# State space stage: dt summed on TensorE, 512-column matmuls, and 3 of 16 dbu products on GpSimd

### Which function is being tuned?

```python
dt = softplus(einsum("bkrl,kdr->bkdl", dts, dt_projs_weight) + bias)
def step(h, inp):
    dtt, ut, bt, ct = inp
    dA = exp(dtt[..., None] * A)
    h = h * dA + (dtt * ut)[..., None] * bt[:, :, None, :]
    y = einsum('bkdn,bkn->bkd', h, ct)
    return h, y
```

### What does the change do?

- dt = relu(z) + log w + (1 - w) + exp(-|z|) is now summed by TensorE: four matmuls with a 128 x 128 unit matrix, for each half of 512 columns, into the bank pz, and ScalarE copies it to spR. The three GpSimd instructions go.
- The pieces of `z_piece` and of `sums` are 512 columns wide instead of 256. The sum of a pair of units stands in one step instead of two.
- Units 4, 9 and 14 of every 16 get their dbu from GpSimd, as dtu_wide x b, 4 units ahead. dtu_wide holds 8 rows of dtu, each repeated 16 times by a DMA from a copy of dtu in DRAM. TensorE makes no dtu broadcast for these units and waits for no dbu of them. dbu gets a fourth buffer.

```diff
+POOL_AT = (4, 9, 14)
+LEAD = 4
...
+        def dt_jobs(h, first):
+            return [(tuple(first + 6 * half + n for n in (0, 1, 3, 5)), ("dt", h, half)) for half in range(2)]
...
+            [job for h in range(HALVES) for job in dt_jobs(h + 1, 2 * HU * h + 3) + z_jobs(h + 2, 2 * HU * h + 26)]
...
-            return (2 * p + 5, 2 * p + 6) if p % (UNITS // 2) == 0 else (2 * p + 4, 2 * p + 5)
+            return 2 * p + 5 if p % (UNITS // 2) == 0 else 2 * p + 4
...
+            def group_dtu(prep, pair):
+                sp.wait_ge(dtu_done, prep + 1)
+                sp.dma_start(dtu_copy[pair], spE[:]).then_inc(dtu_stored, DMA)
+                for part in range(PARTS):
+                    for half in range(2):
+                        group_dma(spE, prep, pair, half, part, 2 + half, dtu_loaded)
+                    if part == 1:
+                        sp.wait_ge(dtu_stored, (prep + 1) * DMA)
+            def widen(b, u):
+                _, pair, ki, _, s, cg = unit(u)
+                if not (isinstance(b, int) and b * BU + u == POOL_AT[0]):
+                    sp.wait_ge(pool_dbu_done, b * POOL_UNITS + pool_before(u))
+                r0 = ki * BLK + cg * GROUP + s * D8
+                sp.dma_start(dtu_wide[:],
+                             dtu_copy[pair, r0:r0 + D8, :].unsqueeze(0).to_broadcast([NS, D8, L])).then_inc(wide_loaded, DMA)
...
             def body(b, has_next):
                 for h in range(HALVES):
+                    widen(b, h * HU + POOL_AT[1])
...
+                        group_dt(prep, 1 - pair)
+                    widen(b, h * HU + POOL_AT[2])
+                        group_dtu(prep, 1 - pair)
+                        if h < HALVES - 1:
+                            widen(b, (h + 1) * HU + POOL_AT[0])
...
+                elif kind == "dt":
+                    if n == 0:
+                        pe.wait_ge(sp_w1, b * HALVES + job[1] + 1)
+                        pe.wait_ge(sp_ln, b * HALVES + job[1] + 1)
+                    mm = nc.tensor.matmul(bank[:, :], same[:], (spR, spL, spW, spE)[n][:, cols], start=(n == 0), stop=(n == 3))
...
-                        last = nc.tensor.matmul(py[32 * g:32 * g + 32, q * (HALF // 2):(q + 1) * (HALF // 2)], ssum[:, s, :], v,
-                                                start=False, stop=(q == 1 and p % (UNITS // 2) == UNITS // 2 - 1))
+                        last = nc.tensor.matmul(py[32 * g:32 * g + 32, :], ssum[:, s, :], v,
+                                                start=False, stop=(p % (UNITS // 2) == UNITS // 2 - 1))
...
-                    pe.wait_ge(dbu_done, ONE + img * BU + u + 2)
+                    if not on_pool(u + 1):
+                        pe.wait_ge(dbu_done, ONE + img * DVE_UNITS + dve_before(u + 1) + 1)
                     broadcast_dt(*((img, u + 1) if u + 1 < BU else (img + 1, 0)))
-                if u + 2 < BU or has_next:
-                    broadcast_dtu(*((img, u + 2) if u + 2 < BU else (img + 1, u + 2 - BU)))
+                following = u + 3 if on_pool(u + 2) else u + 2
+                if not on_pool(u + 1) and (following < BU or has_next):
+                    broadcast_dtu(*((img, following) if following < BU else (img + 1, following - BU)))
...
             def step(img, u, has_next, b, v):
                 times_c(img, u)
+                if on_pool(u + LEAD):
+                    pool_scan_input(img, u + LEAD)
                 h, at_u = divmod(u, HU)
-                    if at_u == AT_REST:
-                        log1p_rest(prep)
-                    elif at_u == AT_LOGSUM:
-                        log1p_sum(prep)
-                    elif at_u == AT_SUM:
-                        dt_sum(prep)
-                    elif at_u == AT_U:
-                        times_u(prep, (h + 1) % 2, img * NBLK + (h + 1) // 2)
+                if at_u == AT_U and (h + 1 < HALVES or has_next):
+                    times_u(img * HALVES + h + 1, (h + 1) % 2, img * NBLK + (h + 1) // 2)
```

More of the change, by code:

```diff
@@ L49, in unit, with on_pool, pool_before, dve_before @@
     return blk, pair, ki, 2 * ki + pair, s, cg
-def ssm_phase(nc, io, xy):
+def on_pool(u):
+    return u % HU in POOL_AT
+def pool_before(u):
+    return u // HU * len(POOL_AT) + sum(at < u % HU for at in POOL_AT)
+def dve_before(u):
+    return u - pool_before(u)
+def ssm_phase(nc, io, xy, dtu_copy):
     with ExitStack() as ctx:
@@ L92, in ssm_phase @@
         grp = [sb(f"grp{p}", [128, PARTS, HALF]) for p in range(2)]
-        dbu = [sb(f"dbu{i}", [128, L]) for i in range(3)]
+        dbu = [sb(f"dbu{i}", [128, L]) for i in range(LEAD)]
+        dtu_wide = sb("dtu_wide", [128, L])
         hst = [sb(f"hst{i}", [128, L]) for i in range(NH_ST)]
@@ L120, in bc_jobs @@
         def bc_jobs(nb, k, *slots):
-            return [(slot, ("bc", nb, k, *divmod(n, 2))) for n, slot in enumerate(slots, 4 - len(slots))]
+            return [((slot, slot + 1), ("bc", nb, k, *divmod(n, 2))) for n, slot in enumerate(slots)]
         def z_jobs(h, first):
-            return [(first, ("z", h, 0)), (first + 4, ("z", h, 1))]
+            return [((first,), ("z", h, 0)), ((first + 2,), ("z", h, 1))]
+        def dt_jobs(h, first):
+            return [(tuple(first + 6 * half + n for n in (0, 1, 3, 5)), ("dt", h, half)) for half in range(2)]
         SLOT_JOBS = sorted(
[L129 to L134, removed]
+            [job for h in range(HALVES) for job in dt_jobs(h + 1, 2 * HU * h + 3) + z_jobs(h + 2, 2 * HU * h + 26)]
+            + bc_jobs(0, 1, 1, 15, 17, 19) + bc_jobs(0, 3, 21, 23, 29, 33)
+            + [((143, 144), ("dts", 1, 0)), ((145, 146), ("dts", 1, 1))]
+            + bc_jobs(1, 0, 147, 149, 151, 157) + bc_jobs(1, 2, 175, 177, 179, 181))
+        FIRST_JOBS = ([("dts", 0, 0), ("dts", 0, 1), ("z", 0, 0), ("z", 0, 1)]
+                      + [("bc", 0, 0, j, half) for j in range(2) for half in range(2)] + [("dt", 0, 0), ("dt", 0, 1)]
+                      + [("bc", 0, 2, j, half) for j in range(2) for half in range(2)] + [("z", 1, 0), ("z", 1, 1)])
         FIRST_BANKS = (pz, py)
@@ L138, in pieces, with sum_step @@
         def pieces(job):
-            return [(0, q) for q in range(2)] if job[0] == "z" else [(i, q) for q in range(2) for i in range(2)]
+            return {"z": 1, "dt": 4}.get(job[0], 2)
         def ahead(job):
-            return job[0] != "z" and job[1] == 1 or job[0] == "z" and job[1] >= HALVES
-        def sum_steps(p):
-            return (2 * p + 5, 2 * p + 6) if p % (UNITS // 2) == 0 else (2 * p + 4, 2 * p + 5)
+            return job[1] >= HALVES if job[0] in ("z", "dt") else job[1] == 1
+        def sum_step(p):
+            return 2 * p + 5 if p % (UNITS // 2) == 0 else 2 * p + 4
         def prep_at(img, u, at, has_next):
@@ L201, in load_u, with group_dma @@
                     sp.dma_start(udup[i * BLK:(i + 1) * BLK, :], src).then_inc(u_loaded, DMA)
[L203 to L213, removed]
+            def group_dma(t, prep, pair, half, part, q, loaded):
+                sp.dma_start(grp[pair][q * GROUP:(q + 1) * GROUP, part, :],
+                             t[part * GROUP:(part + 1) * GROUP, half * HALF:(half + 1) * HALF]).then_inc(loaded, DMA)
@@ new lines, in group_dt @@
+            def group_dt(prep, pair):
+                sp.wait_ge(dt_done, (prep + 1) * 2)
+                for part in range(PARTS):
+                    for half in range(2):
+                        group_dma(spR, prep, pair, half, part, half, dt_loaded)
+            def group_dtu(prep, pair):
+                sp.wait_ge(dtu_done, prep + 1)
+                sp.dma_start(dtu_copy[pair], spE[:]).then_inc(dtu_stored, DMA)
+                for part in range(PARTS):
+                    for half in range(2):
+                        group_dma(spE, prep, pair, half, part, 2 + half, dtu_loaded)
+                    if part == 1:
+                        sp.wait_ge(dtu_stored, (prep + 1) * DMA)
@@ L219, in body @@
+            group_dtu(0, 0)
+            widen(0, POOL_AT[0])
             def body(b, has_next):
                 for h in range(HALVES):
-                    if h == HALVES - 1 and not has_next:
-                        break
                     blk, pair = divmod(h, 2)
-                    if pair == 1:
+                    more = h < HALVES - 1 or has_next
+                    prep = b * HALVES + h + 1
+                    widen(b, h * HU + POOL_AT[1])
+                    if pair == 1 and more:
@@ L260, in _, with x_cols @@
             group_variances(0, 0, 1)
-            pe.wait_ge(s_w, 18 * DMA)
+            pe.wait_ge(s_w, 19 * DMA)
             pe.wait_ge(s_xn, 2)
-            def x_cols(i, b, k, part):
+            def x_cols(i, b, k, half):
                 v = xy[i][:, bass.ds(b * L, L)]
                 if k % 2 == 0:
-                    return v[:, part * (HALF // 2):(part + 1) * (HALF // 2)]
-                return rows(v)[:, part * (WW // 4):(part + 1) * (WW // 4), :]
+                    return v[:, half * HALF:(half + 1) * HALF]
```

(92 more changed lines are left out.)

90 lines of the change are left out of this document (39 added, 51 removed).

### What does the profiler show before the change?

How to read it: one execution, slowest core, us unless ns; L and a number is a source line. 1 busy time by engine, 2 the same in 40 slices (tenths; PEclk the granted TensorE clock), 3 DMA queues, 4 the chain that set the end, 5 groups by cost and what they waited for, 6 DMA issues and landing times. The chain is left out here.

```text
span 2617.1 us, 30246 instructions
## 1 busy us (share of the span) xinstructions
PE 2247.3 (86%) x11010; PEld 884.1 (34%) x11010; DVE 1706.4 (65%) x1328; ACT 1013.6 (39%) x1155; POOL 1171.6 (45%) x499
## 2 busy tenths in 40 slices
PE   7986789867898678986757889999988899999998
PEld 3321222211222113221111245445431455555554
DVE  4699999999999999999997644554543311111111
ACT  2344454454444544444434344444432311212111
POOL 0588887888888888888883010000001200000000
PEclk9999999999999999998899699999985999999999
DMA  3101011010110101101002142322403011010100
GB/s 87 25 17 25 20 38 26 17 25 17 37 31 17 25 17 33 33 17 25 17 17 66 44 95 57 81 65 57 107 14 101 11 52 48 25 48 24 46 26 12
DMA packets 46397, 101.08 MB, mean 39 GB/s; under 512 B 14312, under 2 KB 15272, under 8 KB 45864
## 3 DMA queue, kind: packets, MB, share of 16 engines
q1 hardware_dynamic: 46248, 99.16, 14.9%
HBM read 32.99 MB, written 9.50 MB: 16 GB/s over the span
## 5 line engine op out<-in xcount | busy, mean ns | idle before, releaser
L664 POOL TENSOR_TENSOR hc<-hst,bc 128x1024 f32<-128x1024 f32 x384 | 902.8, 2360 | 244.0 <-DVE hst L612 214.8
L612 DVE TENSOR_TENSOR_SCAN hst<-pda,dbu 128x1024 f32<-128x1024 f32 x384 | 875.0, 2279 | 12.3 <-DVE dbu L603 10.3
L312 PE MATMUL pda<-grp,sel 32*128 32x512 f32 x1536 | 457.7, 672 | 276.9 <-DVE dbu L603 276.0
L476 ACT ACTIVATE pda<-pda,a_neg 128x1024 f32<-128x1024 f32 x384 | 417.5, 1087 | 587.8 <-PE pda L312 587.4
L603 DVE TENSOR_TENSOR dbu<-pdtu,bc 128x1024 f32<-128x1024 f32 x384 | 461.6, 1202 | 56.3 <-PE pdtu L323 55.0
L323 PE MATMUL pdtu<-grp,sel 32*128 32x512 f32 x1536 | 458.0, 674 | 0.0
L349 PE MATMUL py<-hc,ssum 128*32 128x256 f32 x3072 | 344.4, 521 | 3.3 <-POOL hc L664 3.0
L1627 DVE SCALAR_TENSOR_TENSOR termA<-pA,b,gA 128x1024 f32<-128x1024 f32 x16 | 20.6, 1285 | 462.7 <-PE pB L1492 450.6
L312 PEld LDWEIGHTS pda<-grp,sel 32*128 32x128 f32 x1536 | 120.8, 191 | 539.3 <-DVE dbu L603 480.0
L1534 ACT ACTIVATE hid<-ph,b 128x1024 f32<-128x1024 f32 x96 | 107.0, 1115 | 450.9 <-PE ph L1476 450.9
L298 PE MATMUL pz<-xy,wbc 128*128 (+1 forms) x480 | 228.7, 565 | 0.0
(11 more groups left out here) (203 smaller groups left out, 2381.3 us busy)
## 6 DMA issues: line engine op xcount, KB each, us to landing
grp<-spR SPq DMA_DIRECT2D x192, 64.0 KB, 2.0
grp<-spE SPq DMA_DIRECT2D x192, 64.0 KB, 2.0
stack<-hi SPq DMA_DIRECT2D x64, 128.0 KB, 2.4
stack<-lo SPq DMA_DIRECT2D x64, 128.0 KB, 2.4
gA<-gates_scratch SPq DMA_DIRECT2D x16, 512.0 KB, 4.3
udup<-xy SPq DMA_DIRECT2D x24, 256.0 KB, 3.6
stack<-hb SPq DMA_DIRECT2D x32, 128.0 KB, 2.4
stack<-lb SPq DMA_DIRECT2D x32, 128.0 KB, 2.4
```

What stands on the lines that cost most here:

```text
L312: last = nc.tensor.matmul(pda[u % 2][:, half * HALF:(half + 1) * HALF], sel[r:r + GROUP, 2 * s + half, :], grp[pair][r:r + GROUP, 2 * ki + ...
L476: nc.scalar.activation(pda[u % 2][:], pda[u % 2][:], ACT.Exp, scale=a_neg[:, g:g + 1]).then_inc(decay_done, 1)
L612: nc.vector.tensor_tensor_scan(o(hst[u % NH_ST]), o(pda[u % 2]), o(dbu[u % 3]), 0.0, ALU.mult, ALU.add).then_inc(scan_done, 1)
L664: nc.gpsimd.tensor_tensor(hc[u % N_HC][:], hst[u % NH_ST][:], bc[:, k, 1, :], ALU.mult).then_inc(hc_done, 1)
```

### What were the times without the change?

| | before |
|---|---|
| time, median of three | 2626.14 us |
| profiled execution: its time, its span | 2618.86 us, 2617.1 us |
| TensorE busy over the span | 2247.3 us (86%) |
| VectorE busy | 1706.4 us (65%) |
| ScalarE busy | 1013.6 us (39%) |
| GpSimd busy | 1171.6 us (45%) |
| scan, L612, VectorE | 384 x 2279 ns |
| dbu, L603, VectorE | 384 x 1202 ns |
| hc, L664, GpSimd | 384 x 2360 ns |
| sums, L349, TensorE | 3072 instructions, 344.4 us busy |

### Faster or slower?

New time over old: 1.031, so slower.

The changed kernel takes 2713.81 us (median of four runs, 2698.73 to 2717.56) against 2628.67 us before it: ratio 1.031, 95% interval 1.0266 to 1.0355. It is 3.1% slower, where 2580 us was forecast.

A forecast was written before the change was run, and what follows sets the result against it. The prediction took VectorE to bound the state space stage: -80 us for dbu products leaving it, +15 for late scans, +15 for GpSimd, +5 for TensorE's lumps, sum -45, so 2581 us; it predicted 2580 us, range 2548 to 2618 us.

The forecast's parts named there:

- VectorE sets the time of the whole stage: State space stage: VectorE sets the time, 3.31 us a unit in its steady stretch, with TensorE idle 1.05 us of that.
- the price of TensorE's changed work: TensorE in the stage: unit-matrix products offset by cheaper sums, net nothing, but work in lumps before the broadcasts: +5 us.
- The prediction's strongest rival: dt broadcast of short units delayed, GpSimd waiting for repeated dtu; 4.5 us lost in each of 24 halves, 2653 us; slower 0.06.
- the 80 us of the dbu products: VectorE in the stage: 72 dbu products leave it, each 1.11 us of the chain, together -80 us.
- the forecast's own +15 and +15 us: Stage: +15 us for 72 scans starting late before GpSimd's dbu units, +15 us for GpSimd's fullness and the repeated dtu.
- the sums were to give back 150 to 230 us of TensorE: TensorE's sums: eight 512-column instructions need about as long for two units as eight of 256 for one, saving 0.4 to 0.6 us a unit.
- The unit-matrix products were put at 181 us of TensorE: TensorE's dt sum: 24 x 8 products, each two instructions of 0.47 us, 181 us.
- forecast to start 0.2 us late: VectorE scan before a unit with GpSimd's dbu: no dbu to hide behind, some 0.2 us late, 72 times: +15 us.
- full but not the limit: GpSimd in the stage: 46.8 us of work in 16 units of 49.6 us, 94% full, three scan buffers of slack; +15 us.

### Why was the prediction wrong?

The main cause of the slowdown is the packing of TensorE's b, c and dts matmuls into neighbouring slots. A unit has two slots for such filler work; before the change it held one 512-column piece's worth of it (as two pieces of 256 columns), after it two 512-column pieces. With only the 512-column matmuls and the new slots the kernel took 2704.2 us (before: 2629.6); with the same matmuls in the old slots it took 2620.1 us. That is 84 us (90 us by the ratios to the kernel before), as much as the whole slowdown of 80 to 85 us. The packed and the spread kernel differ in nothing but these slots and those of the z matmuls, which moved by one; that packing costs the same in the changed kernel isn't shown by a run of its own, since there the dt products fill the slots into which the pieces would be spread. But the stretch is the same: the six units 7 to 12 of the second image (counted from 0) took 22.1 us before, 29.9 us with the new slots alone and 31.2 us after. The second cost is the unit-matrix products that sum dt on TensorE: in the changed kernel, leaving out three of the four gave back 63 us, yet the first 16 units of an image still took 69.5 us, where they took 59.9 us before. The costs don't simply add, so no run gives each its share of the changed kernel's loss.

The prediction point by point:

- It said that VectorE sets the time of the whole stage, at 3.31 us a unit, with TensorE idle 1.05 us in each. That was read from a quiet unit and an average over 300 us. An image is six halves of 16 units. In half 1 of the second image TensorE was busy 57.8 of 60.2 us before the change, and for all of the 22.1 us of those six units; the other images are alike. There nothing that is taken from VectorE helps, and all that delays TensorE counts.
- The step that failed is the price of TensorE's changed work: "net nothing, but the work is now in lumps before the broadcasts: +5 us". The packing alone measured 84 us, and TensorE's net work wasn't nothing: its busy time over the span rose from 2247.3 to 2432.6 us. The traces show TensorE's matmuls in the order of the program, so the broadcasts of each unit stand behind what lies in its slots. A 512-column piece of b or c with x transposed takes 1.9 us; two in a unit, with 1.07 us of broadcasts and 0.5 us of sums, make 5.4 us where VectorE needs 3.3. And the slots of units 1 to 7 of the half, from which the pieces were taken, gave nothing back: with them empty units 0 to 7 took 25.7 us, with the pieces in them 25.6. In half 5 the packing also made TensorE wait 0.67 and 0.75 us at a time for ScalarE to empty the one bank, but such waits add up to only 5.2 us of the stage.
- The prediction's strongest rival was close: products and double sums that delay the broadcasts, with 2653 us, and a chance of 0.06 for any slowdown. It had the right wait, but it didn't name the b and c pieces, and it put 4.5 us on every half, where the loss lies in halves 1, 5 and 6 (+12.8, +5.0 and +4.3 us). Its 24 x 4.5 = 108 us less the 80 us of the dbu products give 2654 us; the forecast's own +15 and +15 us are left out of it.
- Mis-sized: the sums were to give back 150 to 230 us of TensorE, since eight 512-column instructions would take about as long as eight of 256 columns. They take 2.07 us where hc is read transposed and 1.06 us where it is read in order; the 256-column ones took 1.05 to 1.21 and 0.64 us. So their time went by the columns, not by the number of instructions. TensorE's busy time for sums fell from 344.4 to 312.6 us, by 32.
- The unit-matrix products were put at 181 us of TensorE. Their four groups were busy 190 us (53.1 + 46.1 + 46.1 + 45.1) from 100 to 1300 us of the span, for 82 of the 96 instructions of each, so about 223 us in all. That they cost nothing net was wrong: with three of four left out the kernel took 2650.5 us instead of 2713.8, and with all of them added to the 512-column kernel with packed slots 2730.2 instead of 2704.2. These two differences, 63 and 26 us, aren't of the same thing: the first was taken with three dbu products of 16 on GpSimd, so with shorter units on VectorE, and in the second three GpSimd instructions of a half leave as the products come. Which of these makes the gap isn't shown.
- dbu products on GpSimd were to give 80 us and cost 30. They gave 16 us (2730.2 with all dbu on VectorE, 2713.8 with three of 16 on GpSimd). In half 4, where TensorE has slack, they gave 55.0 - 52.2 = 2.8 of the 3.3 us that leave VectorE; in half 1 they gave nothing, 70.5 to 72.7 us. The scan ahead of each such unit was forecast to start 0.2 us late (the rows that this was read from give 607.69 - 607.56 = 0.13). That was met at unit 8 and exceeded elsewhere. The timeline after shows the scans of units 8 and 13; before the second, 2.00 us of sums stand in front of the dt broadcast:

```profile
637.44 2.29 DVE L664 TENSOR_TENSOR_SCAN hst<-pda,dbu 128x1024 f32<-128x1024 f32 x1 [0.23 <-ACT pda L533]
...
649.62 2.00 PE L404 MATMUL py<-hc,ssum 128*32 128x512 f32 x8
...
651.55 0.70 PE L369 MATMUL pda<-grp,sel 32*128 32x512 f32 x2
...
653.84 2.29 DVE L664 TENSOR_TENSOR_SCAN hst<-pda,dbu 128x1024 f32<-128x1024 f32 x1 [0.65 <-ACT pda L533]
```

- GpSimd was rightly called full but not the limit: its own wait for scans grew from 214.8 to 352.0 us.
- Not foreseen: between the two profiled executions, 17 us after the last scan, told of below.

The measured sum, by differences of medians when the parts are added in this order: 512 columns in the old slots -10 us, new slots +84, dt on TensorE +26, dbu on GpSimd -16, together +84 us. In another order the terms would differ, as the 63 us of the products show.

### What carries over to other kernels?

A stage average hides the stretch that counts: cut the stage by its own unit of work and look for pieces in which another engine is already full, before work is moved to that engine. On an engine that works in order, extra work has to be spread so that each step's sum stays under the step of the engine that sets the time; the same 512-column matmuls made this kernel 2.9% slower or 0.5% faster by their slots alone. Here half as many matmuls of twice the width saved 32 of 344 us, so take the price of the wider instruction from a trace of the same access pattern.

### What did the runs show of the hardware?

**Reading x or hc transposed costs TensorE nearly double.** At a granted clock of 1.00 a pair of fp32 instructions with 512 columns of x took 1.12 us read in order and 1.96 us with a step of 32 elements; eight 512-column instructions of the sums took 1.06 and 2.07 us. The timeline of the kernel after, sums of both kinds:

```profile
473.82 1.06 PE L404 MATMUL py<-hc,ssum 128*32 128x512 f32 x8
...
629.50 2.07 PE L404 MATMUL py<-hc,ssum 128*32 128x512 f32 x8
```

The Trainium skill, Advanced Engine Details and Errata, section SBUF Cachelines, says that there is a penalty when every access falls into another 16-byte line. These traces agree, with 1.96 us against 1.12 us; a step of 32 fp32 elements is 128 bytes.

**Wider sums lowered the granted clock, in the stage and behind it.** With nothing changed but the sums at 512 columns, a pair of units in one step, the granted clock over the span fell from 0.954 to 0.911; over all executions it was 0.938 to 0.951 in the 19 of the kernel before beside it and 0.905 to 0.920 in the 10 with wider sums. The part behind the last scan, whose instructions are the same, took 1234.2 us instead of 1218.3, though the execution profiled before is one of the fastest. Five other kernels with wider sums show the same (1233.3 to 1235.7 us), the one with dt on GpSimd and three dbu there less (1224.2 us). Its first stretch in windows, before:

```profile
1398.80:1417.00 18.20, 12.33 (x48) 3.25 (x40) 7.21 (x11) 4.63 (x8) 4.62 (x2) 0.91 0.45 116
1417.00:1500.00 83.00, 67.82 (x139) 18.16 (x140) 53.43 (x62) 34.51 (x45) 2.80 (x2) 0.71 0.21 61
```

and with the sums alone at 512 columns:

```profile
1405.50:1523.70 118.20, 96.79 (x173) 24.27 (x165) 61.75 (x73) 39.16 (x53) 7.39 (x4) 0.62 0.20 61
```

A clock of 0.62 over the first 118 us, where it was 0.91 and 0.71 over the first 101 us: TensorE spent more of that time at 1.2 GHz and less at 2.4 GHz. In halves 3 and 4 of the stage TensorE was busy 33.8 and 37.1 us of some 54 before and 38.5 and 38.6 us with the wider sums, where the clock fell from 0.96 and 0.97 to 0.79 and 0.83. A lower clock lengthens the busy time by itself, so these figures don't tell cause from effect. Why the wider sums end at the lower clock stays open. The low clock isn't what made the change slow: the 512-column kernel with the old slots ran at 0.917 over the span, much like the 0.913 of the changed kernel, and was 0.5% faster than before. It may add to it where TensorE is the limit, in units 7 to 13 of the kernel after (0.89), but the kernel with 512 columns and new slots alone lost its 7.8 us there at a clock of 1.00.
